# Expert blocks ordered by groups of four batches, with the output turned and stored among them

**Trace summary.** One profiled execution on the slowest core, in us unless ns is written; L12 is line 12 of the kernel. 1 busy time (PEld: TensorE's weight loads), 2 busy tenths in 40 slices (PEclk: granted clock), 3 DMA queues, 4 the chain that ended last, 5 costly groups with the idle time before them and its releaser, 6 DMA issues. The chain is left out here.

```text
span 2401.9 us, 42549 instructions
## 1 busy us (share of the span) xinstructions
PE 2078.2 (87%) x13855; PEld 1668.3 (69%) x13855; DVE 1887.1 (79%) x6062; ACT 1174.6 (49%) x2216; POOL 1065.2 (44%) x1271
## 2 busy tenths in 40 slices
PE   2699989999999999899999999998479999999945
PEld 1377767677676776677767777676368888888834
DVE  2468888888888888888888888887558888888822
ACT  0244544545545445445454544544257676776612
POOL 3012444444544444444455444443536565665510
PEclk9689999999999999999999999999689999999956
DMA  5811221112211112111121111211156666666468
GB/s 189 341 27 36 58 67 45 54 45 57 69 45 54 45 48 74 48 54 45 45 77 49 54 45 47 72 37 34 33 164 190 191 192 186 182 193 182 125 238 321
DMA packets 163512, 243.96 MB, mean 102 GB/s; under 512 B 31039, under 2 KB 110478, under 8 KB 163296
## 3 DMA queue, kind: packets, MB, share of 16 engines
q1 hardware_dynamic: 141408, 192.68, 27.8%
q0 software_dynamic: 17280, 31.84, 4.1%
q10 hardware_dynamic: 4608, 16.78, 1.7%
HBM read 115.95 MB, written 95.56 MB: 88 GB/s over the span
## 5 line engine op out<-in xcount | busy, mean ns | idle before, releaser
L1047 PE MATMUL pvp<-va,pT 128*128 128x129 f32 x4096 | 501.0, 278 | 5.3 <-ACT pT L596 2.0
L1047 PEld LDWEIGHTS pvp<-va,pT 128*128 128x128 f32 x4096 | 490.0, 194 | 21.2 <-issue 8.8
L1180 POOL DMA_INDIRECT token_rows<-res x284 | 318.9, 1123 | 227.1 <-DVE res L1291 154.5
L699 DVE TENSOR_REDUCE mxs<-mxp 128x1 f32<-128x512 f32 x512 | 336.9, 684 | 18.4 <-PE mxp L924 13.6
L1337 PEld LDWEIGHTS e_yp<-w2s,hid 128*128 128x128 f32 x2272 | 294.1, 192 | 69.6 <-ACT hid L1226 45.9
L1337 PE MATMUL e_yp<-w2s,hid 128*128 128x128 f32 x2272 | 306.2, 278 | 26.1 <-ACT hid L1226 23.9
L510 POOL DMA_INDIRECT expert_slots<-rows,slot_i x256 | 276.4, 1080 | 90.4 <-issue 90.4
L467 POOL TENSOR_TENSOR rstd<-var,neghalf 128x4 f32<-128x4 f32 x128 | 168.8, 1319 | 323.9 <-DVE negm L690 319.7
L1019 PE MATMUL stp<-qhl,klh 128*128 128x512 f32 x512 | 250.1, 489 | 56.8 <-ACT pT L596 50.7
L596 ACT ACTIVATE pT<-stp 128x512 f32<-128x512 f32 x512 | 279.2, 595 | 41.0 <-PE stp L1021 29.8
L1226 ACT ACTIVATE hid<-e_hp,b1c 128x512 f32<-128x512 f32 x284 | 193.4, 681 | 139.4 <-PE e_hp L1329 126.6
(11 more groups left out here) (227 smaller groups left out, 4120.9 us busy)
## 6 DMA issues: line engine op xcount, KB each, us to landing
w1p<-w_parts SPq DMA_DIRECT2D x71, 512.0 KB
expert_slots<-fill SPq DMA_DIRECT2D x32, 660.0 KB, 11.5
e_rows<-expert_slots SPq DMA_DIRECT2D x71, 264.0 KB
w2s<-in_w SPq DMA_DIRECT2D x71, 256.0 KB
xs<-in_x SPq DMA_DIRECT2D x32, 512.0 KB, 3.5
token_rows<-rows SPq DMA_DIRECT2D x32, 512.0 KB
f_rows<-token_rows SPq DMA_DIRECT2D x32, 512.0 KB, 5.8
out<-f_cols ACTq DMA_DIRECT2D x32, 512.0 KB, 5.2
```

The source lines that it names most:

```text
L699: v.reduce_max(mxs[:, qt, n % 2:n % 2 + 1], mxp[n % 2][:], AX).then_inc(s["mx_read"], 1)
L1047: last = mm(pvp[qt % 2][:, 0:VA], pT[c][:, kt, n * P:(n + 1) * P], va[k][:, kt, :], start=(kt == 0), stop=(kt == NT - 1))
L1180: g.indirect_dma_start(out=tokens, out_offset=bass.IndirectOffsetOnAxis(ap=res[n % 2][:, q, TOKEN:TOKEN + 1].bitcast(I32), axis=0), in_=re ...
```

**Starting point.**

| | us |
|---|---|
| median of three runs | 2429.64 |
| the profiled execution | 2403.61 |
| its span | 2401.9 |
| TensorE busy | 2078.2 (87%) |
| VectorE busy | 1887.1 (79%) |
| ScalarE busy | 1174.6 (49%) |
| GpSimd busy | 1065.2 (44%) |
| one load of an image, from issue to landing (median) | 5.8 |
| one store of an image, from issue to landing (median) | 5.2 |

**Reference program.**

```python
def _L1_ffn_ref(h, gate_w, gate_b, w1, b1, w2, b2):
    ...                                   # T = 32768 tokens, E = 8, C = 5120 slots an expert
    idx = jnp.argmax(probs, axis=-1)
    prb = jnp.take_along_axis(probs, idx[:, None], axis=1)[:, 0]
    pos = (jnp.cumsum(one_hot, axis=0) * one_hot).sum(-1).astype(jnp.int32) - 1
    kept = pos < C
    buf = jnp.zeros((E, C, D), dtype=h.dtype).at[idx, pos_safe].set(x, mode='drop')
    hmid = jax.nn.relu(jnp.einsum('ecd,edf->ecf', buf, w1) + b1[:, None, :])
    ybuf = jnp.einsum('ecf,efd->ecd', hmid, w2) + b2[:, None, :]
    y_tok = ybuf[idx, pos_g] * (prb * kept)[:, None]
    ...
t = t + _L1_ffn_ref(_ln_t(t), ...)
x = _from_tokens(t, x)                    # (32, 1024, 128) -> (32, 128, 32, 32)
```

**Modification.** The table gives the blocks in another order: for each group of four batches in turn, for each expert in turn, the blocks that the group's tokens began (from snapshots of the running counts, taken after every fourth batch). The row loads get four buffers. The output stage goes into the expert stage: from block 20 on, TensorE turns half an image in each block, ScalarE and VectorE copy halves by turns, and SyncE issues the loads and stores of images among those of rows and weights. One of the two PSUM banks of the block's own turn is given to it. What is left after the last block uses six banks.

```diff
+RBUF = 4
+OBUF = 4
+SPAN = 4
+SPB = SPAN * N // BLK
+NSEG = B // SPAN * E
+FIRST = 20
...
+                    if b % SPAN == SPAN - 1:
+                        v.tensor_copy(snap[:, b // SPAN, :], run[:, 0, :])
...
-                step(v.tensor_scalar(nblk[:], run[0:1, 0, :], float(CAP), None, ALU.min))
...
+                step(v.tensor_scalar(held[:], snap[:].rearrange(flat), float(CAP), None, ALU.min))
...
+        def wait_results(eng, n):
+            for k in range(2):
+                eng.wait_ge(stored[k], (n + 1 - k) // 2 * (G * 16))
...
+            def load_done(b):
+                if b < 0 or b >= B:
+                    return
+                wait_results(sp, min(b // SPAN * SPB + SPB + E - 1, NBLKS))
+                if b >= OBUF:
+                    sp.wait_ge(s["f_turned"], (b - OBUF) * 2 + 2)
+                sp.dma_start(done_rows[b % OBUF][:], tokens[bass.ds(b * N, N)].rearrange("(p t) c -> p t c", p=P))\
+                    .then_inc(f_loaded[b % OBUF], 16)
+
+            def store_out(b):
+                if b < 0 or b >= B:
+                    return
+                sp.wait_ge(s["f_lo_ready"], b + 1)
+                sp.wait_ge(s["f_hi_ready"], b + 1)
+                sp.dma_start(out[b:b + 1].rearrange("o c n -> (o c) n"), cols[b % 2][:]).then_inc(out_stored[b % 2], 16)
+
             load_rows(0)
             load_weights(0)
-            load_rows(1)
+            for n in range(1, RBUF):
+                load_rows(n)
             load_weights(1)
             for n in range(NBLKS):
-                if n >= 1 and n + 1 < NBLKS:
+                if n >= 1 and n + RBUF - 1 < NBLKS:
                     sp.wait_ge(s["e_kept"], n)
-                    load_rows(n + 1)
+                    load_rows(n + RBUF - 1)
                 if n + 2 < NBLKS:
                     if n >= 2:
                         sp.wait_ge(s["e_y_done"], n - 1)
                         sp.wait_ge(s["e_yb_ready"], (n - 1) * 2)
                     load_weights(n + 2)
+                if n >= FIRST - 2 and (n - FIRST) % 2 == 0:
+                    load_done((n - FIRST) // 2 + 1)
+                    store_out((n - FIRST) // 2 - 2)
+            step = (NBLKS - 1 - FIRST) // 2
+            for b in range(step - 1, B):
+                load_done(b + 3)
+                store_out(b)
...
+        def evict(x, copy, eng):
+            b, e = x // 2, x % 2
+            eng.wait_ge(s["f_turned"], x + 1)
+            if b >= 2:
+                eng.wait_ge(out_stored[b % 2], b // 2 * 16)
+            copy(cols[b % 2][:].rearrange("c (m e) -> c e m", e=2)[:, e, :], bank(x)[:])\
+                .then_inc(s["f_hi_ready" if e else "f_lo_ready"], 1)
...
                 relu(n + 1, 0)
+                if (n - FIRST) % 2 == 0:
+                    evict(n - FIRST, a.copy, act)
...
                     result(n - 1, lambda: u_parts(n + 1))
+                if (n - FIRST) % 2 == 1:
+                    evict(n - FIRST, v.tensor_copy, dve)
...
+            def turn_out(x):
+                b, e = x // 2, x % 2
+                free = x if x <= NBLKS - FIRST else x - 5 if x >= NBLKS - FIRST + 6 else 0
+                if free >= 1:
+                    pe.wait_ge(s["f_lo_ready"], (free + 1) // 2)
+                if free >= 2:
+                    pe.wait_ge(s["f_hi_ready"], free // 2)
+                if e == 0:
+                    pe.wait_ge(f_loaded[b % OBUF], b // OBUF * 16 + 16)
+                for q in range(Q4):
+                    last = nc.tensor.transpose(bank(x)[:, q * P:(q + 1) * P], done_rows[b % OBUF][:, e * Q4 + q, :], ident[:])
+                last.then_inc(s["f_turned"], 1)
...
                 layer1(n, 3)
+                turn_out(n - FIRST)
                 layer2(n, 2)
...
-def output_program(nc, tokens, out, sems):
```

More of the change, by code:

```diff
@@ L103, in token_program @@
         w1h = [sb(f"w1h{k}", [P, 2, F]) for k in range(2)]
[L104 to L111, removed]
+        upto = sb("upto", [P, E, E])
+        level = sb("level", [P, NBLK])
+        snap = sb("snap", [P, B // SPAN, E])
+        held = sb("held", [P, NSEG])
+        past = sb("past", [P, NSEG, NBLK])
+        filled = sb("filled", [P, B // SPAN, E])
+        fresh = sb("fresh", [P, B // SPAN, E])
+        tri = sb("tri", [P, B // SPAN, E, E])
+        ends, total = sb("ends", [P, B // SPAN, E]), sb("total", [P, B // SPAN])
+        shift_row, seg_expert = sb("shift_row", [P, NSEG + 1]), sb("seg_expert", [P, NSEG + 1])
+        reach, inside = sb("reach", [P, NSEG + 2]), sb("inside", [P, NSEG + 1])
+        picked = sb("picked", [P, 2, NSEG + 1])
+        blk = sb("blk", [P, 4])
+        blk_i, level_i = sb("blk_i", [P, 1], I32), sb("level_i", [P, NBLK], I32)
+        seg_i = sb("seg_i", [P, NSEG], I32)
         xs = [sb(f"xs{k}", [P, N]) for k in range(2)]
@@ L447, in _ @@
                                   base=0, channel_multiplier=0))
-            chain(g.iota(level_i[:], pattern=[[0, E], [BLK, NBLK]], base=0, channel_multiplier=0))
+            chain(g.iota(level_i[:], pattern=[[BLK, NBLK]], base=0, channel_multiplier=0))
             chain(g.tensor_copy(level[:], level_i[:]))
-            chain(g.iota(kidx_i[:], pattern=[[1, NBLKS], [0, E]], base=0, channel_multiplier=0))
-            chain(g.tensor_copy(kidx[:], kidx_i[:]))
+            chain(g.iota(seg_i[:], pattern=[[0, B // SPAN], [1, E]], base=0, channel_multiplier=0))
+            chain(g.tensor_copy(seg_expert[:, 0:NSEG], seg_i[:]))
+            chain(g.memset(seg_expert[:, NSEG:NSEG + 1], 0.0))
+            chain(g.iota(blk_i[:], pattern=[[0, 1]], base=0, channel_multiplier=1))
+            chain(g.tensor_copy(blk[:, 0:1], blk_i[:]))
+            chain(g.tensor_scalar(blk[:, 1:2], blk[:, 0:1], float(BLK), 0.0, ALU.mult, ALU.add))
+            chain(g.tensor_scalar(shift_row[:, NSEG:NSEG + 1], blk[:, 1:2], -1.0, float(E * CAP), ALU.mult, ALU.add))
+            chain(g.memset(reach[:, 0:1], 1.0))
+            chain(g.memset(reach[:, NSEG + 1:NSEG + 2], 0.0))
             chain(g.memset(gwc[:], 0.0))
@@ L635, in step @@
                     dve.wait_ge(s["table"], tc[0])
-                dve.wait_ge(s["gate_chain"], B * GL)
-                step(v.tensor_scalar(nblk[:], run[0:1, 0, :], float(CAP), None, ALU.min))
[L639 to L648, removed]
@@ L649, in table @@
-                step(v.tensor_tensor(tabs[:, 1, :], tabs[:, 1, :], tabs[:, 2, :], ALU.add))
-                step(v.tensor_scalar(block_row[:], tabs[:, 1, :], float(E * NBLK), float(BLK), ALU.min, ALU.mult))
-                step(v.tensor_scalar(block_expert[:], tabs[:, 0, :], float(E - 1), None, ALU.min))
+                ng = B // SPAN
+                flat = "p g e -> p (g e)"
+                dve.wait_ge(s["slot_ready"], B)
+                step(v.tensor_scalar(held[:], snap[:].rearrange(flat), float(CAP), None, ALU.min))
@@ new lines, in table @@
+                step(v.tensor_tensor(past[:], held[:].unsqueeze(2).to_broadcast([P, NSEG, NBLK]),
+                                     level[:].unsqueeze(1).to_broadcast([P, NSEG, NBLK]), ALU.is_gt))
+                step(v.reduce_sum(filled[:].rearrange(flat), past[:], AX))
+                step(v.tensor_copy(fresh[:, 0, :], filled[:, 0, :]))
+                step(v.tensor_tensor(fresh[:, 1:ng, :], filled[:, 1:ng, :], filled[:, 0:ng - 1, :], ALU.subtract))
+                step(v.tensor_tensor(tri[:], upto[:].unsqueeze(1).to_broadcast([P, ng, E, E]),
+                                     fresh[:].unsqueeze(2).to_broadcast([P, ng, E, E]), ALU.mult))
@@ new lines, in table @@
+                step(v.reduce_sum(ends[:].rearrange(flat), tri[:].rearrange("p g e f -> p (g e) f"), AX))
+                step(v.reduce_sum(total[:], filled[:], AX))
+                step(v.tensor_tensor(ends[:, 1:ng, :], ends[:, 1:ng, :],
+                                     total[:, 0:ng - 1].unsqueeze(2).to_broadcast([P, ng - 1, E]), ALU.add))
+                step(v.tensor_scalar(reach[:, 1:NSEG + 1], ends[:].rearrange(flat), blk[:, 0:1], None, ALU.is_le))
+                step(v.tensor_tensor(inside[:], reach[:, 0:NSEG + 1], reach[:, 1:NSEG + 2], ALU.subtract))
@@ new lines, in table @@
+                step(v.tensor_tensor(held[:], filled[:].rearrange(flat), ends[:].rearrange(flat), ALU.subtract))
+                step(v.scalar_tensor_tensor(out=shift_row[:, 0:NSEG], in0=seg_expert[:, 0:NSEG], scalar=float(NBLK), in1=held[:],
+                                            op0=ALU.mult, op1=ALU.add))
+                step(v.tensor_scalar(shift_row[:, 0:NSEG], shift_row[:, 0:NSEG], float(BLK), None, ALU.mult))
+                step(v.tensor_tensor(picked[:, 0, :], inside[:], shift_row[:], ALU.mult))
@@ L653, in _ @@
+                step(v.tensor_tensor(picked[:, 1, :], inside[:], seg_expert[:], ALU.mult))
+                step(v.reduce_sum(blk[:, 2:4], picked[:], AX))
+                step(v.tensor_tensor(block_row[:], blk[:, 2:3], blk[:, 1:2], ALU.add))
+                step(v.tensor_copy(block_expert[:], blk[:, 3:4]))
```

(112 more changed lines are left out.)

**Estimate beforehand.** TensorE was taken to bound the expert stage, and transfers the output stage. 119.6 - 31 (transposes) - 40 (remaining tail) = 49 us gained, so 2430 - 49 = 2381 us, with a range of 2356 to 2408.

**Outcome.** Faster: a run takes 3.3% less time than it did.

The median is 2347.18 us (ten runs, 2337.49 to 2361.85) against 2428.19 us (ten runs, 2418.17 to 2435.8): the ratio is 0.9673, with a 95% interval of 0.9645 to 0.97, so 79 us less (73 to 86); the medians differ by 81. The prediction was 2381 us with a range of 2356 to 2408; the kernel is faster by more than that.

What follows compares the result with a forecast made beforehand.

Steps and rivals of the forecast that it cites:

- 119.6 us of output stage: End of the kernel before: from the last expert matmul, at 2282.3 us, to the span's end at 2401.9 us.
- 40 us of tail: After the last expert matmul: 14 us until results land, 18 us of loads and stores, about 8 us for last copies and store.
- As TensorE sets the pace, all of it counts: 51 x 0.60 = 31 us: Blocks 20 to 70: 51 half images, four transposes each, lengthen the expert stage by 31 us in full.
- The price: Blocks 20 to 70: four transposes cost TensorE 0.60 us, taken from 12.6 us over 21 blocks of the block's own turn.
- The pace: Expert stage: TensorE sets the pace, busy 151.76 of 160 us, with the DMA engines busy 0.67 of the time.
- The longer working out of the table of blocks: Ahead of the expert blocks: costs nothing, as the table ended at 1734.45 us while scatters ran on to 1743.39.
- The copies and the stores kept up: Expert blocks: copies, 0.69 us on VectorE, one per two blocks, fit its idle time (busy 138 of 160 us).
- 0.87: Expert blocks with turning: DMA engines' share, 0.20 more for an image's load and store per two blocks of 14.6 us.
- The way to a slower kernel that was named: Expert blocks: SyncE's queue waits for results; blocks growing 2 us instead of 0.60 cost 102 us, giving 2452 us; slower 0.07.

**Why the prediction was right in direction and too small in size.**

The prediction had three terms: 119.6 us of output stage go; 31 us come back, because each of 51 half images costs TensorE 0.60 us and TensorE sets the pace of the blocks; and 40 us of tail stay. That made 49 us gained. By the ratio of the runs 79 us were measured, with an interval of 73 to 86 (the medians, 2428.19 and 2347.18 us, differ by 81).

**The main cause of the gain is that the output's transfers moved under the expert blocks.** In two profiles on one chip, one of each kernel, the stretch behind the last block shrank from 119.1 to 30.8 us, 88.3 us less, and the blocks that carry the turning grew by 11.6 us; with the token stage's and the first blocks' 0.1 us that makes the 76.6 us between the two spans. With the turning put back behind the blocks, and all else of the change kept, the kernel took 2402.9 us, 0.9912 of the time before: 58 us of the gain were lost (0.9912 - 0.9673 = 0.024 of 2428 us). The other part of the gain, 0.9 points of the ratio, is there without any turning among the blocks: the tail was then 93.1 us instead of 119.5, and the first store was issued 5.9 us into it instead of 22.6. By the code, the first images no longer wait for the last block's results, no stage starts afresh, and there are more PSUM banks and another queue for the stores; which of these counts was not run.

**What failed: "As TensorE sets the pace, all of it counts: 51 x 0.60 = 31 us".** The prediction charged the four transposes of each half image with the 0.60 us that four are busy, and let all of it lengthen the blocks. They grew by 11.6 us (the pair on one chip) and 15.5 us (the first profile of each kernel) instead of 31, and both halves of the step were wrong.

The price. Four transposes are busy for 0.60 us from the start of the first to the end of the last, but the next matmul does not wait for that end: in the changed kernel it starts 0.44 us after the first of the four. Blocks in which TensorE has no idle time tell the same: most often they are 6.8 us apart in the kernel before, 7.22 to 7.24 us with four transposes and 7.66 us with eight, 0.43 us for each four. 51 x 0.43 = 22 us, not 31. TensorE's busy time agrees: by their own records the transposes of 53 half images are busy for 31.6 us, but the total over the 51 blocks rose only from 355.4 to 378.3 us, 22.9 us.

The pace. By matmul records TensorE was busy 0.95 of the blocks before, from which the prediction drew its "sets the pace"; by its weight loads it was at 315.0 of 375.4 us, 0.84. The Trainium skill, "Perfetto Trace Analysis", section "Identifying the Most-Contended Engine", says that matmul busy time is a poor measure of how near TensorE is to its limit, because pipelined instructions look smaller in the trace, and names the weight loads' busy share as one of two better ones. The trace agrees as far as it goes: with eight transposes, where TensorE has no idle time in 47 of 51 blocks, that share rose to 0.91 (360.4 of 397.6 us).

TensorE had 20.0 us of idle time in the 375.4 us, 18.2 us of it waits for ScalarE's hidden parts, and part of the new work went into them. In the pair of profiles on one chip the idle time fell from 18.8 to 8.2 us. The runs that changed how much TensorE turns among the blocks show it more plainly:

| transposes per half image | 51 blocks, us | TensorE busy, us | idle, us |
|---|---|---|---|
| kernel before | 375.4 / 378.6 / 375.6 | 355.4 / 356.5 / 356.8 | 20.0 / 22.1 / 18.8 |
| none (turning behind the blocks) | 384.7 / 380.6 | 358.4 / 357.5 | 26.3 / 23.1 |
| one | 386.7 | 364.0 | 22.8 |
| four (the change) | 390.9 / 387.2 | 378.3 / 379.0 | 12.6 / 8.2 |
| eight | 397.6 | 392.7 | 4.9 |

(One profile for each number; the second of "none" has two row buffers instead of four.) From none to eight TensorE is busy 34 to 35 us more, and the blocks grow by 13 to 17 us. Only with eight is it the sole pace-setter, with nearly even blocks of 7.7 us. With four it had no idle time in 28 and 29 of the 51 blocks, before the change in 15 to 22: a block's length is set by turns by TensorE's own work and by its waits for ScalarE. Which link of that loop is the longest the runs do not settle. The step from one transpose to four, 0.5 to 4.2 us, is not clear of noise, as the two profiles of the changed kernel differ by 3.7 us. And some 2 to 9 us of the growth over the kernel before are there in the new order with nothing turned among the blocks; against that, the turning itself added 2.5 to 10.3 us. Moving the four transposes to behind the fourth part of the second layer changed the blocks by 2.6 us (393.5 and 390.9 us), no more than that noise.

**The tail's size was also off.** It was put at 40 us: 14 for the last results, 18 for transfers, 8 for the last copies and the last store. Measured were 31.2 us: 12.8 and then 18.4 for all the rest (four loads and seven stores), since the last store is one of the transfers already counted, and turns and copies run beside transfers. That is 9 us of the miss.

So the miss in the stages of that pair, 76.6 instead of 49 us, is 9 us in the tail and 19 us in the blocks (11.6 instead of 31). Of these 19, some 9 are the price (TensorE's busy time rose by 22.1 us there) and the rest filled waits (its idle time fell by 10.6 us).

**What held.** The longer working out of the table of blocks costs nothing, as predicted: it ended at 1751.85 us, and the token stage's scatters ran on to 1759.52. The copies and the stores kept up: the copies waited 0.9 us for a store in 51 blocks. The DMA engines' share rose to 0.76, where the prediction had worked out 0.87. The way to a slower kernel that was named, SyncE held up by waits for results and holding weights back, did not come about: its waits for results, 11.7 and 6.8 us, lie one behind the other from the last block on, where no weights are left to load, and none of TensorE's waits in the 51 blocks was ended by a load.

**What stays open.** The blocks without any turning took 384.7 and 380.6 us in the new order, against 375.4 to 378.6 us in the old one. The blocks themselves are the same, so weights or addresses could play a part, or chance; the profiles are of single executions and partly of different chips. Why ScalarE is late with its fourth hidden part is open too: in a block of the kernel before it starts it at 2045.90 us, idle since 2043.84, where the records of the matmuls that it needs end at 2044.71.

**What to carry to other kernels.**

A stage bound by transfers that follows a stage bound by compute is worth interleaving, and what makes it possible is an order of work in which early outputs are finished early. Here moving the turning under the blocks was worth 58 us, out of a stretch of 93 us. The Trainium skill, "Perfetto Trace Analysis", section "Optimization Strategy", has the general form: where the most-contended engine changes over a kernel, interleaving the regimes may help. This case agrees, with those 58 us. Price the work that goes in by how far it puts off the engine's next instruction, or by what it adds to the engine's total busy time, not by its own busy time, and set the engine's idle time against it: TensorE, at 95% by its matmul records, took in transposes with 31.6 us of busy time of their own for 22.9 us of total busy time, and the blocks grew by 11.6 to 15.5 us.

**What the runs showed of the hardware.**

At a granted clock of 1.00, four transposes of 128x128 fp32 put off TensorE's next matmul by 0.43 us, though they are busy for 0.60 us. The output's transfers cost less of the DMA engines among the blocks than in a stage of their own: from before to after the rate rose by 61 GB/s (176 to 237) and the share by 0.13 (0.63 to 0.76), where the output stage before had a share of 0.91 for 329 GB/s, which would make 0.17. Times differ from chip to chip: the kernel before took 2418 to 2430 us in seven executions on one and 2383 to 2398 us in four on two others, and two of its executions on one chip differed by 16 us (2382.6 and 2398.5). So profiles that are to be subtracted from one another have to come from one chip, and even then the stages say more than the spans.
